# A small audio tower on one core: the first x tile on a second DMA queue, a scale folded into the last weight, and the order of the tail

**Profiler page.** The page is one execution under the profiler, slowest core; times in us unless marked ns, Lnnn a source line. Parts: engine busy times, 40 slices in busy tenths (PEclk is TensorE's granted clock), DMA queues, the critical chain, the costliest instruction groups (busy, mean ns, idle before and its releaser), DMA issues.

```text
span 234.5 us, 4877 instructions
## 1 busy us (share of the span) xinstructions
PE 210.6 (90%) x2040; PEld 171.3 (73%) x2040; DVE 153.9 (66%) x285; ACT 108.9 (46%) x194; POOL 56.0 (24%) x102
## 2 busy tenths in 40 slices
PE   6859999999998799978979899989788799999993
PEld 6758988888887688866636545656577678887872
DVE  1313993999999999999866665667963752051215
ACT  0633378336329438431346512888332495117610
POOL 5000062000020000000489516599004200321011
PEclk9988999999999999999999999999999999999999
DMA  6999999999930000054000000000000000000101
GB/s 244 299 243 367 238 225 317 219 253 232 225 86 0 0 3 0 0 195 163 0 3 4 3 3 3 3 4 3 3 3 0 1 3 0 0 0 3 45 0 46
DMA packets 8560, 20.15 MB, mean 86 GB/s; under 512 B 1225, under 2 KB 6490, under 8 KB 7003
## 3 DMA queue, kind: packets, MB, share of 16 engines
q1 hardware_dynamic: 8503, 19.82, 31.6%
q10 hardware_dynamic: 34, 0.02, 0.0%
HBM read 19.31 MB, written 0.52 MB: 85 GB/s over the span
## 4 chain that ended last, share of the span: by engine, by line
PE 54%; DVE 20%; ACT 14%; DMA 5%; issue 5%; SPq 0%; ACTq 0%; DVEq 0%
PE psA L1320 10%; DMA region_x<-in_x 5%; PE psA L1429 5%; PE psA L1369 5%; PE psA L1493 4%; DVE region_raw L818 4%; PE psA L1508 3%; PE psA L1679 3%; ACT trees L678 3%; DVE trees L832 3%; DVE trees L818 2%; PE psA L1568 2%; PE psB L1308 2%; ACT region_raw L562 2%; DVE region_raw L866 2%
## 5 line engine op out<-in xcount | busy, mean ns | idle before, releaser
L1320 PE MATMUL psA<-region_wT,region_xT 128*128 128x256 f32 x256 | 61.7, 385 | 0.0
L1320 PEld LDWEIGHTS psA<-region_wT,region_xT 128*128 128x128 f32 x256 | 47.3, 194 | 5.4
L832 DVE TENSOR_TENSOR trees<-region_xT 128x1024 f32<-128x1024 f32 x16 | 19.0, 1219 | 12.7 <-ACT region_xT L549 12.7
L549 ACT ACTIVATE region_xT<-psB 128x512 f32<-128x512 f32 (+3 forms) x36 | 17.8, 544 | 19.5 <-PE psB L1308 19.5
L486 POOL TENSOR_TENSOR region_xT<-region_xT,mask_seq 128x512 f32<-128x512 f32 x8 | 8.8, 1129 | 49.9 <-DVE region_xT L985 49.9
L562 ACT ACTIVATE region_raw<-region_raw 128x2048 f32<-128x2048 f32 x8 | 15.3, 1916 | 9.6 <-DVE region_raw L866 9.6
L866 DVE SCALAR_TENSOR_TENSOR region_raw<-blocksum,region_xT 128x2048 f32<-128x2048 f32 x8 | 18.5, 2354 | 0.2
L818 DVE TENSOR_TENSOR region_raw<-region_raw 128x2048 f32<-128x2048 f32 (+2 forms) x12 | 16.8, 1400 | 0.3
L1308 PE MATMUL psB<-ident,region_x 128*128 128x128 f32 x96 | 13.6, 280 | 2.6 <-DMA region_x<-in_x 2.6
L818 DVE TENSOR_TENSOR trees<-trees 128x1024 f32<-128x1024 f32 (+1 forms) x16 | 15.3, 958 | 0.6
L1308 PEld LDWEIGHTS psB<-ident,region_x 128*128 128x128 f32 x96 | 11.8, 144 | 4.3 <-DMA region_x<-in_x 2.8
(11 more groups left out here) (213 smaller groups left out, 399.7 us busy)
## 6 DMA issues: line engine op xcount, KB each, us to landing
region_x<-in_x SPq DMA_DIRECT2D x5, 1024.0 KB, 16.9
region_raw<-in_L_tok_conv_w SPq DMA_DIRECT2D x4, 1024.0 KB, 13.1
diag_space<-in_x SPq DMA_DIRECT2D x2, 1024.0 KB, 19.7
region_raw<-in_L_attn_w SPq DMA_DIRECT2D x2, 1024.0 KB, 6.2
region_x<-in_x SPq DMA_DIRECT2D x1, 960.0 KB
proj_space<-in_L_tok_proj_w SPq DMA_DIRECT2D x1, 768.0 KB, 14.9
region_raw<-in_L_attn_Wk SPq DMA_DIRECT2D x2, 256.0 KB, 8.0
region_raw<-in_L_attn_Wv SPq DMA_DIRECT2D x2, 256.0 KB, 8.3
```

The lines of the kernel that those rows point to most:

```text
L549: last = nc.scalar.activation(dst[:, g0:g1, :, 0:n1], src[:, g0:g1, :, 0:n1], ACT.Copy)
L832: made = tree(V.tensor_tensor(out=buf[:, 4 * half:4 * half + 4, :], in0=xT[:, i % 2, k:k + 4, :], in1=xT[:, i % 2, k + 4:k + 8, :], op=op))
L1320: last = M(psA[:, i % 2, 0:D], xT[:, i % 2, 2 * q + k, dh * P:(dh + 1) * P], wT[:, 2 * q + k, dh, :], start=(q == 0 and k == 0 and dh == 0 ...
```

**Old kernel.**

| | before |
|---|---|
| median of 3 runs | 236.1 us (235.84 to 237.29) |
| profiled execution, its own time | 236.24 us |
| its span in the profile | 234.5 us, 4877 instructions |
| TensorE busy | 210.6 us (90%) |
| VectorE busy | 153.9 us (66%) |
| ScalarE busy | 108.9 us (46%) |
| GpSimd busy | 56.0 us (24%) |
| main DMA queue | 19.82 MB, 31.6% of 16 engines' span |

**Reference program.**

```python
blocks = x.reshape(B, nb, bs, D)                  # 64, 8, 16, 256 (padded from 125 to 128 frames)
conv_out = jnp.einsum('bnkd,odk->bno', blocks, conv_w) + conv_b
mean = blocks.mean(axis=2, keepdims=True)
std_pool = jnp.sqrt(((blocks - mean) ** 2).sum(axis=2) / (bs - 1))
max_pool = blocks.max(axis=2)
h = jnp.concatenate([conv_out, std_pool, max_pool], axis=-1) @ proj_w.T + proj_b
h = layernorm(h) * ln_g + ln_b + pos_table[:nb]
...
h = h + attention(layernorm(h))
h = h + routed_ffn(layernorm(h))
h = h + spiral_conv_and_mlp(layernorm(h))
# the last map
out = jnp.einsum('bsk,nk->bsn', layernorm(h), CB)
h = h + out * (SCB * (1.0 / 127.0)) + bias
```

**Modification.** The two halves of the first x tile are issued by ScalarE, ahead of its own small loads, and no longer by SyncE. A new function, `centre_cb`, lets ScalarE scale the rows of the last map's weight CB by SCB/127 and subtract their mean before TensorE transposes it; it stands between the first small eviction and the square root of the standard deviation (`std(0)`), which moves there from within the last tile's evictions. VectorE's scaling of SCB, its centring of the transposed weight, and TensorE's product for the mean are left out. The transposes of the small weights wait bank by bank. In the last map one VectorE operation scales and adds, where two did, and in the tail the square roots and reciprocals stand in another order.

```diff
-                'L0_attn_bv2', 'L0_attn_bo', 'L0_ffn_w_router', 'L1_attn_b2', 'L1_ffn_SCB', 'L1_ffn_bias']
+                'L0_attn_bv2', 'L0_attn_bo', 'L0_ffn_w_router', 'L1_attn_b2', 'L1_ffn_bias']
...
-                'L1_attn_phazor_init_im', 'L1_attn_last_conv_re', 'L1_attn_last_conv_im', 'L0_attn_bq', 'L0_ffn_w_router']
+                'L1_attn_phazor_init_im', 'L1_attn_last_conv_re', 'L1_attn_last_conv_im', 'L0_attn_bq', 'L0_ffn_w_router', 'L1_ffn_SCB']
...
# SyncE
             load_conv_w(0)
-            load_x(0, 0)
-            load_x(0, 1)
             load_conv_w(1)
...
# ScalarE
+            def centre_cb():
+
+                act.wait_ge(raw_in, 16 * (2 + len(SMALL)))
+                act.wait_ge(cols_out, 2)
+                cb = small_raw[:, len(SMALL) - 1, :, :]
+                nc.scalar.activation(scb[:, :], both('L1_ffn_SCB'), ACT.Copy, scale=1.0 / 127.0).then_inc(scb_made, 1)
+                act.wait_ge(scb_made, 1)
+                for o in range(DH):
+                    nc.scalar.activation(cb[:, o, :], cb[:, o, :], ACT.Copy, scale=scb[:, o:o + 1],
+                                         accum_out=cb_sum[:, o:o + 1]).then_inc(cb_summed, 1)
+                act.wait_ge(cb_summed, DH)
+                nc.scalar.activation(cb_sum[:, :], cb_sum[:, :], ACT.Copy, scale=-1.0 / D).then_inc(cb_summed, 1)
+                act.wait_ge(cb_summed, DH + 1)
+                for o in range(DH):
+                    nc.scalar.activation(cb[:, o, :], cb[:, o, :], ACT.Identity, bias=cb_sum[:, o:o + 1]).then_inc(cb_centred, 1)
...
+            for half in range(2):
+                k0, k1 = half * KB // 2, (half + 1) * KB // 2
+                act.dma_start(x_half(half), bass.AP(tensor=a['x'].tensor, offset=k0 * D,
+                                                    ap=[[NFRAME * D, SEQ], [KB * D, NB], [1, (k1 - k0) * D]])).then_inc(x_in_slot[half], 16)
             for j, name in enumerate(COLS):
                 act.dma_start(colrow[j:j + 1, :], a[name].rearrange("(a d) -> a d", a=1)).then_inc(cols_in, 16)
...
-            tile_a(3, ((1, lambda: conv_out(1)), (3, lambda: square(2, 0)), (4, lambda: square(2, 1)), (6, lambda: std(0))))
+            tile_a(3, ((1, lambda: conv_out(1)), (3, lambda: square(2, 0)), (4, lambda: square(2, 1))))
             small_out(0)
+            centre_cb()
+            std(0)
             small_out(1)
...
                 t = 2 + n
+                act.wait_ge(ln_mv[1], 2 * LN_CB + n + 1)
+                nc.scalar.activation(sd[:, t:t + 1], mv[:, t, 1:2], ACT.Sqrt, bias=eps[:, 0:1]).then_inc(ln_sd[1], 1)
                 act.wait_ge(trans_done[1], T_CB + n + 1)
                 nc.scalar.activation(uT[:, :, t * P:(t + 1) * P], tail_T(t)[:, 0:D].rearrange("p (h n) -> p h n", h=DH),
                                      ACT.Copy).then_inc(trans_evac[1], 1)
-                act.wait_ge(ln_mv[1], 2 * LN_CB + n + 1)
-                nc.scalar.activation(sd[:, t:t + 1], mv[:, t, 1:2], ACT.Sqrt, bias=eps[:, 0:1]).then_inc(ln_sd[1], 1)
...
# VectorE
                 dve.wait_ge(cb_done, pr + 1)
                 rstd(LN_CB, pr)
+                dve.wait_ge(hb_made, pr + 1)
                 for t in (2 * pr, 2 * pr + 1):
-                    last = V.scalar_tensor_tensor(out=y[:, t, :], in0=psA[:, 2 + pr, (t % 2) * D:(t % 2 + 1) * D], scalar=rs[:, t:t + 1],
-                                                  in1=R['L1_ffn_SCB'], op0=ALU.mult, op1=ALU.mult)
-                last.then_inc(cb_scaled, 1)
-                dve.wait_ge(cb_scaled, pr + 1)
-                dve.wait_ge(hb_made, pr + 1)
-                V.tensor_tensor(out=pair(h, pr), in0=pair(y, pr), in1=pair(haux, pr), op=ALU.add).then_inc(out_made, 1)
+                    last = V.scalar_tensor_tensor(out=h[:, t, :], in0=psA[:, 2 + pr, (t % 2) * D:(t % 2 + 1) * D], scalar=rs[:, t:t + 1],
+                                                  in1=haux[:, t, :], op0=ALU.mult, op1=ALU.add)
+                last.then_inc(out_made, 1)
...
-            step(V.tensor_scalar(R['L1_ffn_SCB'], R['L1_ffn_SCB'], 1.0 / 127.0, None, ALU.mult))
...
-            centre_weight(cbT, psB[:, 2, D:2 * D], 1)
...
                 V.bn_aggr(mv[:, t, :], st[:, t, :]).then_inc(ln_mv[1], 1)
-                dve.wait_ge(ln_sd[1], LN_CB + n + 1)
+            for t in (2, 3):
+                dve.wait_ge(ln_sd[1], LN_CB + t - 1)
                 V.reciprocal(rs[:, t:t + 1], sd[:, t:t + 1]).then_inc(ln_rs[1], 1)
-            for t in (2, 3):
                 dve.wait_ge(cb_done, t)
+                dve.wait_ge(hb_made, t)
                 dve.wait_ge(ln_rs[1], LN_CB + t - 1)
-                V.scalar_tensor_tensor(out=y[:, t, :], in0=tail_cb(t)[:, 0:D], scalar=rs[:, t:t + 1], in1=R['L1_ffn_SCB'],
-                                       op0=ALU.mult, op1=ALU.mult).then_inc(cb_scaled, 1)
-                dve.wait_ge(cb_scaled, t)
-                dve.wait_ge(hb_made, t)
-                V.tensor_tensor(out=h[:, t, :], in0=y[:, t, :], in1=haux[:, t, :], op=ALU.add).then_inc(out_made, 1)
+                V.scalar_tensor_tensor(out=h[:, t, :], in0=tail_cb(t)[:, 0:D], scalar=rs[:, t:t + 1], in1=haux[:, t, :],
+                                       op0=ALU.mult, op1=ALU.add).then_inc(out_made, 1)
...
# TensorE
                 if n == 0:
                     pe.wait_ge(raw_in, 16 * (2 + len(SMALL)))
-                    pe.wait_ge(ring_drained, TILES * QUADS)
+                if n < 4:
+                    pe.wait_ge(ring_drained, TILES * QUADS - 3 + n)
+                if order[n] == ('s', 6):
+                    pe.wait_ge(cb_centred, DH)
...
                     if t == 2:
-                        pe.wait_ge(w_centred, 2 + j)
+                        pe.wait_ge(w_centred, 2)
...
-            mean_of(wblk, psB[:, 2, :], 0)
+            mean_of(wblk, psB[:, 2, :], 0).then_inc(w_mean, 1)
             s_step(1)
-            mean_of(cbT, psB[:, 2, :], 1).then_inc(w_mean, 1)
```

More of the change, by code:

```diff
@@ L126, in build_tower @@
         router_sum = sb("router_sum", [P, 1])
+        scb, cb_sum = sb("scb", [P, DH]), sb("cb_sum", [P, DH])
         router_col = sb("router_col", [P, DH])
@@ L234, in build_tower @@
         w1_done, silu_done, w2_done, h3_made = sem("w1_done"), sem("silu_done"), sem("w2_done"), sem("h3_made")
-        hb_made, cb_done, cb_scaled, out_made = sem("hb_made"), sem("cb_done"), sem("cb_scaled"), sem("out_made")
+        hb_made, cb_done, out_made = sem("hb_made"), sem("cb_done"), sem("out_made")
+        scb_made, cb_summed, cb_centred = sem("scb_made"), sem("cb_summed"), sem("cb_centred")
         T_ATTN, T_WO, T_FFN, T_SPIRAL, T_MLP, T_CB = range(6)
```

**Predicted.** The prediction took the head to be bound by its transfers and summed 236.1 + 2.3 (head) - 0.5 (middle) - 0.5 (tail) = 237.4 us, range 233.5 to 240.8.

**Effect.** The kernel now needs 3.3% more time.

The kernel became slower: 244.53 us (median of 4 runs, 243.2 to 245.98) against 236.69 us, a ratio of 1.0332 with a 95% interval of 1.0288 to 1.0376. The prediction was 237.4 us.

What follows compares the result with a forecast made beforehand.

Steps and rivals of the forecast that it cites:

- the size of the head: Head: whole transfers alternate, second weight half lands near 14 us, x starts near 16.0 us, 1.8 us late; 2.3 us taken.
- the price if bytes are shared evenly: Head: with bytes shared evenly between the two queues, x would start 4 to 6 us late.
- The middle: TensorE's 2.2 us wait for x's last eviction goes, but VectorE is full from 60 to 108 us; about 0.4 us kept.
- the tail: Tail: the last tile's scaling and addition (0.48 and 0.42 us) become one operation, 0.5 us less.
- The stated way to no slowdown: Head: two queues together move more bytes than one, TensorE's wait of 2.6 us goes, time about 233.8 us.

**Why the prediction was wrong.**

The direction was right and the size was not: 1.3 us slower was forecast (237.4 us against 236.1), and 7.8 us were measured (244.53 us against 236.69).

**The main cause is the second queue.** In one queue, the loads land in the order of use: both weight halves by 9.5 us, the first half of x at 14.2 us. With x on a queue of its own, the second weight half shares the same 16 engines with a megabyte of x and comes 5.4 us later, at 14.9 us. TensorE's program turns the weights before x, so that x lies there and cannot be used. The work behind it is 5.4 us late (third and fourth weight pieces' transposes at 31.93 against 26.52 us). With x put back behind the weights in SyncE's queue, and all else of the change kept, the kernel came back to the time of the kernel before (ratio 1.0013, 0.9958 to 1.0067), or to within 0.9% of it by the median of all ten executions, 238.61 against 236.44 us. With only the queue changed in the kernel before, it took 242.89 us against 236.44 us (ratio 1.0233). The Trainium skill's page "DMA: Bandwidth & Descriptors", section "Queues, rings and completion order", says that SyncE and ScalarE each own a ring on the same 16 engines and no engines of their own, and that an engine takes its queues in turn. The trace agrees: engine shares of about 1.0 from 4 us on, before and after, and while both queues had work (6.6 to 14.9 us) 1.09 MB in one and 1.05 MB in the other, 260 GB/s together.

**The first step that failed is the size of the head.** The prediction took 2.3 us, from whole transfers that alternate and a little more: the second weight half near 14 us, 2 us of transposes, x at 16.0 us, 1.8 us late. It named 4 to 6 us as the price if bytes are shared evenly, and did not use it. Measured were 14.9 us and a start of x at 19.5 us, 5.25 us late, which lies in the price that it set aside. Two terms were short. The queues share bytes about evenly: from 6.6 to 14.9 us they moved 1.09 and 1.05 MB, as much as the weight piece and one half of x. With the second half of x taken off the second queue, the weights still came at 14.5 us. And from the first transpose of that piece to x it took 4.55 us (14.91 to 19.46), not 2. TensorE had idled since about 9.1 us and its granted clock had fallen to 0.50 (1.2 GHz), so 16 transposes took 3.68 us where they took 2.07; and TensorE then waited 0.88 us for VectorE to empty a bank, a wait that lay hidden under the one for x before. The sum for the head: 5.36 us for the landing, 4.55 against 2.06 us for the transposes and that wait, less the 2.60 us that TensorE had waited for x before: 5.25 us. The Trainium skill's page "TensorE: Matmul & The Clock Gate", in "The HAM clock gate", says that the reduced rate is the default and that activity releases it. The rows show two levels, 1.00 and 0.50, the lower one behind the idle time; that it is the default they do not show, since the granted clock was 1.00 in the first 2 us, when TensorE had done nothing yet.

**The second step that failed was left out altogether: the clock further on.** In all four executions of the changed kernel the mean granted clock was 0.963 to 0.965, against 0.992. In its trace there are, besides the head, two stretches at half clock, from about 115.5 us under the first key and value product (5.40 us where it took 3.70) and from about 190.5 us under the second routed product (3.63 where it took 1.97). They cost 1.6 and 1.7 us. The first lies behind 1.46 us of idle time that the middle part of the change opened: TensorE lost its wait of 2.2 us for the last eviction, came early to the normalised transposes and waited there for VectorE. With that idle time filled by 14 spare transposes, the whole change took 241.35 us, and both stretches were gone from its trace. The product was at half clock in both traces with about 1.46 us of idle time there and at full clock in all the others (1.01 us or none), so the idle time is the likely cause, though no run shows that nothing else is. The stretches do not need the second queue: with x in SyncE's queue and TensorE merely held up, so that the work behind was 4.5 us late, the change took 243.43 us, and the kernel before, 4.4 us late, 243.16 us, each with low clock near 190 us in its trace. Nor is it shown that the queue's return ends them: with x put back and the rest of the change kept, five of ten executions had a mean granted clock of 0.970 to 0.978 and took 238.57 to 240.85 us, without a trace that says where. What picks the place is not settled. The instructions around 188 us are the same in all these kernels, with 0.73 and 0.69 us of idle time before the second routed product, and ran at full clock in three of the traces (before, x put back, gap filled) and mostly at half in three (after, both delayed ones); the two other traces, with the queue alone changed and with one half of x moved, went one each way (1.97 and 3.76 us).

**The middle was sized rightly.** The forecast was that VectorE, full from 60 to 108 us, would turn most of TensorE's 2.2 us into a new wait and leave about 0.4 us. The lag behind the kernel before fell from 5.41 us at the head to 5.07 us at the key and value product, by 0.34 us. That the new wait could cost clock was missed.

**So was the tail.** The two operations of 0.48 and 0.42 us became one of 0.48, and the lag fell by 0.43 us (0.5 forecast). With x put back, the profiled span was 233.4 us against 234.5, of which 0.4 us is a head that began earlier in that execution, 0.2 the middle and the rest mostly the tail. The timed ratio does not resolve them.

**The stated way to no slowdown** was that two queues move more bytes than one, at 233.8 us. (By the prediction's own terms, 2.6 us and twice 0.5 us off 236.1, it would be 232.5 us, below its range.) They moved fewer: 260 GB/s together, and 4.87 MB by 19.5 us where the single queue had moved 5.37. If each byte took the time that it takes alone (420 GB/s for weights, 235 for x), an even mix would move 301 GB/s (an estimate, 2 / (1/420 + 1/235)).

The ledger of the span is 5.4 us for the head and 3.3 for the low clock further on, less 0.3 and 0.4 for the middle and the tail: 8.0 us.

**What to carry to other kernels.**

Where the transfer engines are busy throughout, as here, a second queue added no bytes per second; it changed what arrives when, and loads that are used in a fixed order belong in one queue in that order. Price such a change by when the first operand in the program's order has landed under an even share of bytes, and then price the clock too: here the first work behind 5.8 us of idle time ran at half rate. Removing a wait ahead of a saturated engine moves the wait; look at where it opens again. Here 1.46 us of idle time opened there, a product behind it lost 1.7 us to the clock, and the removed wait had gained 0.3.

**What the runs showed of the hardware that was not expected.**

- Two queues together moved about 260 GB/s with all engines busy, less than the 301 GB/s that an even mix of the two streams' own rates would give.
- The first weight piece was hardly delayed by the second queue: TensorE's first weight transposes came at 6.7 us before and at 7.1 us after, and without a second queue they ranged from 6.5 to 8.0 us over four traces. The second piece took the delay.
- A shift in time alone can cost more than its length. Nothing but 90 spare transposes, which put the work behind them 4.4 us later, went with a span 7.5 us longer in the kernel before. Of the other 3.1 us, 1.6 came near 191 us, where TensorE worked at a granted clock of 0.55 (mean of 2 us), and 1.2 in two of the later attention products: one took 2.08 us where it takes 1.48, and in the other TensorE paused for 0.58 us without a releaser that the profile shows. The mean granted clock of that trace was still 0.992, as before, because the spare transposes had taken away the half clock of the head, and 0.983 to 0.997 in its other executions. The pause:

```profile
173.77 0.73 PE psA L1494 x32
174.49 0.58 issue
175.07 0.87 PE psA L1494 x32
```
